# Attention of layers 0 and 1 as one stream of sixteen sequences, with the feed-forward between them in two halves among its units

### Which function is being tuned?

```
H, HD = 16, 8
# layer 0, attention: queries from norm(x), keys and values from ctx[b] (1444 rows)
S = q @ k.T * HD**-0.5 + mask                  # 16 heads, 100 x 1444 for each sequence b
x = x + tanh(g_xattn[0]) * (softmax(S) @ v @ Wo + bo)
# layer 0, feed-forward on the better half of the tokens of each sequence
h = norm(x); r = h @ w_router
y = (gelu(h @ W1 + b1) @ W2 + b2) * sigmoid(r) * (rank(r) < T // 2)
x = x + tanh(g_ffn[0]) * (h + y)
# layer 1, attention: queries from norm(x); one softmax over ctx[b] (keys and values by
# Wqkv_aux), another over the 100 own tokens (keys and values by Wqkv), joined by a head gate
x = x + tanh(g_xattn[1]) * (join(softmax(q @ ka.T) @ va, softmax(q @ k1.T) @ v1) @ Wo1 + bo1)
```

### What does the change do?

The two lists become one list over j = 0 to 15, sequence j of layer 0 for j below 8 and sequence j - 8 of layer 1 above. Maxima, keys, values and queries are prepared ahead across the border as within a layer. The work between the layers is cut in two halves of four sequences and each half into 21 steps, placed at given units: the first from unit 10 of sequence 4 to unit 23 of sequence 5, the second from unit 10 of sequence 8 to unit 23 of sequence 9. Those steps that need PSUM take slots of the same ring of three. From sequence 12 on, every other context is loaded into a second buffer and asked for earlier. GpSimd inverts the roots for the norms in its place in the list; the feed-forward's hidden layer lies in the buffer ctxk. The values of the key mask are placed behind the attention.

```diff
@@ -347,8 +348,19 @@
 
 
 
-        def attention_order(layer):
+        FEED_FORWARD_FROM = 10
+        FEED_FORWARD = [(0, "residual", None), (3, "variance", None), (6, "normalised", None), (8, "turn", "act"),
+                        (10, "route", "dve"), (12, "route_exp", None), (13, "hidden0", "act"), (15, "hidden1", "act"),
+                        (12, "rank0", None), (14, "rank1", None), (16, "rank2", None),
+                        (18, "out0", "dve"), (20, "out1", "dve"),
+                        (22, "centre", None), (24, "variance", None), (27, "normalised", None), (29, "turn", "act"),
+                        (31, "query", "dve"), (33, "own_key", "act"), (35, "own_value", "dve"), (37, "own_split", None)]
+
+
+
+        def attention_order():
             order, unweighed = [], []
+            last = 2 * B - 1
 
             def weigh():
                 order.append(("own_" * unweighed[0][0].startswith("own") + "weigh",) + unweighed.pop(0)[1:] + (None,))
@@ -362,22 +374,27 @@
             def use(kind, j, u, who):
                 order.append((kind, j, u, who))
 
-            order += [("keys", 0, 0, "act"), ("keys", 0, 1, "act")]
-            if layer == 0:
-                order += [("queries", 0, 0, None)]
-            order += [("parts", 0, 0, None), ("values", 0, 0, "act"), ("values", 0, 1, "act")]
-            if layer == 0:
-                order += [("mask", 0, 0, "act"), ("mask", 0, 1, "act")]
+            def feed_forward(units):
+
+                for h in range(2):
+                    for k, (at, kind, who) in enumerate(FEED_FORWARD):
+                        if units == 2 * NCH * (4 + 4 * h) + FEED_FORWARD_FROM + at:
+                            use(kind, h, k, who)
+
+            order += [("keys", 0, 0, "act"), ("keys", 0, 1, "act"), ("queries", 0, 0, None),
+                      ("parts", 0, 0, None), ("values", 0, 0, "act"), ("values", 0, 1, "act"),
+                      ("mask", 0, 0, "act"), ("mask", 0, 1, "act")]
             for m in range(MAXES):
                 use("max", 0, m, "dve")
                 if m == 12:
                     order += [("keys", 1, 0, "act"), ("keys", 1, 1, "act"), ("parts", 1, 0, None)]
             use("row", 0, 0, "dve")
-            placed, taken = 0, layer + 1
-            for j in range(B):
+            placed = 0
+            for j in range(last + 1):
+                layer = j // B
                 for u in range(2 * NCH):
                     ahead = -(-4 * (2 * NCH * j + u + LEAD) // 3)
-                    while placed < min(ahead, MAXES * (B - 1)):
+                    while placed < min(ahead, MAXES * last):
                         use("max", placed // MAXES + 1, placed % MAXES, "dve")
                         placed += 1
                     exp("exp", j, u)
@@ -389,42 +406,68 @@
                         exp("own_exp", j, u - 11)
                     if layer == 1 and u == 16:
                         use("own_sums", j, 0, None)
-                    if j + 1 < B and u in (1, 2):
+                    if j < last and u in (1, 2):
                         use("values", j + 1, u - 1, "act")
-                    if j + 2 < B and u in (6, 7):
+                    if j + 1 < last and u in (6, 7):
                         use("keys", j + 2, u - 6, "act")
-                    if j + 2 < B and u == 10:
+                    if j + 1 < last and u == 10:
                         use("parts", j + 2, 0, None)
-                    if j + 1 < B and u == 20:
+                    if j < last and u == 20 + layer:
                         use("row", j + 1, 0, "dve")
                     if j > 0 and u == LAG:
                         use("sums", j - 1, 0, None)
                     if j > 0 and u > LAG:
                         k, late_one = divmod(u - LAG - 1, 2)
-                        if k < taken + 2:
+                        if k < HEAD_STEPS[(j - 1) // B]:
                             use("taken" if late_one else "turned", j - 1, k, None)
+                    if (j, u) == (4, 7):
+                        use("prepare", 0, 0, None)
+                    feed_forward(2 * NCH * j + u)
             while unweighed:
                 weigh()
-            use("sums", B - 1, 0, None)
-            for k in range(taken + 2):
-                use("turned", B - 1, k, None)
-                use("taken", B - 1, k, None)
+            use("sums", last, 0, None)
+            for k in range(HEAD_STEPS[1]):
+                use("turned", last, k, None)
+                use("taken", last, k, None)
             return order
...
+        def context_of(j):
+
+            return int(j > B + 3 and j % 2 == 0)
+
+        def contexts_until(j):
+
+            return sum(context_of(i) == context_of(j) for i in range(j + 1))
+
+        turned_contexts = [ctxT, early]
+
+        rings = [Ring("a", 3, ORDER), Slots("a2", layer2_order())]
...
-            def stack_own_keys(b):
+                    sp.dma_start(stacks[j % 2][16 * r:16 * r + 16, :, k0:k1], kparts[:, part, k0:k1]
+                                 ).then_inc(sem(f"keys_stacked_{half}"), 16)
+
...
+            ring = rings[0]
+
+            def filled(*use):
+                sp.wait_ge(ring.full, ring.full_count(*use))
+
+            sp.wait_ge(sem("keys_split"), 1)
+            for half in range(2):
+                stack_keys(0, half)
+            filled("values", 0, 1)
+            load_context(1)
+            stack_queries(1)
+            sp.wait_ge(sem("keys_split"), 2)
+            stack_keys(1, 0)
+            stack_keys(1, 1)
+            place_shift(0, 0, 1)
+
+            for j in range(2 * B):
+                further = j + 2 < 2 * B
+                if further and j >= B + 2:
+                    filled("values", j, 1)
+                    if j == B + 2:
+                        filled("out1", 1, FF["out1"])
+                    load_context(j + 2)
+                if 0 < j < 2 * B - 1:
+                    filled("exp", j - 1, 2 * NCH - 1)
+                    stack_keys(j + 1, 1)
+                if j >= B:
+                    place_shift(1, j, j - B + 1)
+                if further:
+                    filled("values", j + 1, 1)
+                    if j < B + 2:
+                        load_context(j + 2)
+                    stack_queries(j + 2)
+                if j < 3:
+                    load_later(j)
+                if 3 <= j < 5:
+                    sp.wait_ge(sem("stages_by_dve"), STEP["key_mask_cleared"])
+                    load_key_masks(range(4 * j - 12, 4 * j - 8))
+                if further:
+                    sp.wait_ge(sem("keys_split"), j + 3)
+                    filled("exp", j, NCH - 1)
+                    stack_keys(j + 2, 0)
+                if j >= B and j + 1 < 2 * B:
+                    filled("own_exp", j, 1)
+                if B - 1 <= j < 2 * B - 1:
+                    stack_own_keys(j + 1)
+                if j + 1 < 2 * B:
+                    place_shift(0, j + 1, j + 2)
...
+                    elif kind == "turn":
+                        if u == FF["turn"]:
+                            pe.wait_ge(sem("halves_normalised"), 2 * j + 2)
+                        else:
+                            pe.wait_ge(sem("later_loaded"), LATER_LOADS)
+                            pe.wait_ge(sem("halves_normalised"), 2 * j + 1)
+                        for i in range(4):
+                            m = pe.transpose(bank(2 * s, D, HALF)[:, i * T:(i + 1) * T], xn[:, 4 * j + i, :], ident[0:T, 0:T])
+                        m.then_inc(ring.full, 1)
+                    elif kind == "route":
+                        pe.wait_ge(ring.emptied["act"], ring.emptied_count("turn", j, FIRST_TURN))
+                        mm(bank(2 * s, T, HALF), wr_bc[:, :], xnT[:, HALF_COLS[j]]).then_inc(ring.full, 1)
+                    elif kind in ("hidden0", "hidden1"):
+                        for k in range(2):
+                            f = 2 * int(kind == "hidden1") + k
+                            m = mm(bank(2 * s + k, 128, HALF), W["f0W1"][:, f * 128:(f + 1) * 128], xnT[:, HALF_COLS[j]])
+                        m.then_inc(ring.full, 1)
+                    elif kind in ("out0", "out1"):
+                        pe.wait_ge(ring.emptied["act"], ring.emptied_count("hidden1", j, FF["hidden1"]))
+                        for k in range(2):
+                            o = bank(2 * s, T, 2 * D)[:, k * D:(k + 1) * D]
+                            q = (2 * int(kind == "out1") + k) * T
+                            for f in range(4):
+                                mm(o, hidden0[:, f, q:q + T], W["f0W2"][:, f, :], start=f == 0, stop=False)
+                            m = mm(o, ones[0:1, 0:T], W["f0b2"][0:1, :], start=False)
+                        m.then_inc(ring.full, 1)
+                    elif kind in ("query", "own_key"):
+                        pe.wait_ge(ring.emptied["act"], ring.emptied_count("turn", j, FF["turn"]))
```

(175 more changed lines are left out.)

397 lines of the change are left out of this document (184 added, 213 removed).

### Where does the old version spend its time?

How to read it: one execution, slowest core, us unless ns; L and a number is a source line. 1 busy time by engine, 2 the same in 40 slices (tenths; PEclk the granted TensorE clock), 3 DMA queues, 4 the chain that set the end, 5 groups by cost and what they waited for, 6 DMA issues and landing times.

```text
span 2587.2 us, 44536 instructions
## 1 busy us (share of the span) xinstructions
PE 2151.9 (83%) x18344; PEld 1348.5 (52%) x18344; DVE 1562.2 (60%) x2322; ACT 1192.6 (46%) x2283; POOL 568.4 (22%) x201
## 2 busy tenths in 40 slices
PE   4799999747888896459999999999999997555488
PEld 2467666524656564234555555555555544333366
DVE  5665666345666673667686868686868473543421
ACT  1345554312555454136575656575757561111132
POOL 1100110011100010144444444444444230000000
PEclk7799999866999998578999999999999988576689
DMA  5445442033445430200000000000000000023100
GB/s 84 72 73 90 55 64 34 1 52 50 60 65 70 66 41 9 77 1 0 13 1 13 1 13 1 13 1 13 1 1 1 13 1 12 5 103 83 46 1 7
DMA packets 100209, 84.33 MB, mean 33 GB/s; under 512 B 43233, under 2 KB 95331, under 8 KB 99627
## 3 DMA queue, kind: packets, MB, share of 16 engines
q1 hardware_dynamic: 99146, 81.39, 18.4%
q10 hardware_dynamic: 864, 0.15, 0.1%
HBM read 41.78 MB, written 0.41 MB: 16 GB/s over the span
## 4 chain that ended last, share of the span: by engine, by line
PE 54%; DVE 24%; ACT 6%; issue 6%; DMA 5%; POOL 2%; SPq 1%; DVEq 0%; ACTq 0%; POOLq 0%
PE psum L596 52%; DVE M L1949 6%; DMA ctxT<-in_ctxT 4%; DVE n L1879 4%; DVE arena L1632 3%; ACT arena L1314 2%; DVE arena L1934 2%; POOL rk L1471 1%; DMA M<-arena 1%; ACT arena L1198 1%; DVE stat L1960 1%; ACT arena L1163 1%; ACT arena L1167 1%; DVE n L1880 1%; DVE M L1968 1%
## 5 line engine op out<-in xcount | busy, mean ns | idle before, releaser
L1198 ACT ACTIVATE arena<-psum 121x800 f32<-121x800 f32 (+2 forms) x400 | 334.8, 839 | 328.2 <-PE psum L596 324.4
L1471 POOL TENSOR_TENSOR rk<-n,exponents 121x16 f32<-121x16 f32 (+1 forms) x112 | 348.4, 3111 | 498.3 <-DVEq L1881 498.1
L1314 ACT ACTIVATE arena<-psum,rk 121x100 f32<-121x100 f32 (+2 forms) x1248 | 310.2, 362 | 70.8 <-POOL rk L1471 51.5
L1627 DVE CUSTOM_DVE_ANT_0 arena<-psum,arena 100x722 bf16<-100x722 f32 x256 | 225.3, 907 | 143.1 <-PE psum L596 137.9
L1632 DVE TENSOR_REDUCE arena<-psum 100x1 f32<-100x722 f32 x256 | 222.5, 904 | 146.3 <-PE psum L596 145.9
L596 PE MATMUL psum<-qeff,xkT 128*121 128x400 f32 (+2 forms) x832 | 299.4, 503 | 5.7 <-DVEq L1939 5.4
L596 PE MATMUL psum<-arena 121*9 121x100 f32 (+3 forms) x6928 | 282.5, 256 | 7.5 <-ACT arena L1390 4.8
L596 PE MATMUL psum<-late,xkT 128*121 128x512 f32 (+2 forms) x448 | 227.8, 634 | 6.0 <-DVEq L1939 2.7
L596 PEld LDWEIGHTS psum<-qeff,xkT 128*121 128x121 f32 (+2 forms) x832 | 149.8, 183 | 157.8 <-issue 115.5
L596 PEld LDWEIGHTS psum<-arena 121*9 121x9 f32 (+3 forms) x6928 | 180.6, 97 | 65.6 <-ACT arena L1390 9.3
L1983 DVE TENSOR_TENSOR arena<-arena,mB 121x1600 f32<-121x1600 f32 (+1 forms) x96 | 201.2, 2136 | 5.5 <-DVE xn L1893 1.7
(11 more groups left out here) (433 smaller groups left out, 3167.9 us busy)
## 6 DMA issues: line engine op xcount, KB each, us to landing
ctxT<-in_ctxT SPq DMA_DIRECT2D x25, 722.0 KB, 4.9
arena<-arena SPq DMA_DIRECT2D x48, 181.5 KB, 5.8
late<-arena SPq DMA_DIRECT2D x48, 181.5 KB, 5.9
arena<-arena SPq DMA_DIRECT2D x48, 179.5 KB, 7.3
late<-arena SPq DMA_DIRECT2D x48, 179.5 KB, 7.4
ctxk<-in_ctx SPq DMA_DIRECT2D x11, 665.5 KB
arena<-in_e_W SPq DMA_DIRECT2D x2, 2048.0 KB, 10.2
M<-arena SPq DMA_DIRECT2D x132, 12.5 KB
```

What stands on the lines that cost most here:

```text
L1198: act.activation(P3[0:r, d % PROBS, :].rearrange("p (a k) -> p a k", a=2), slot(s, r, GROUP), ACT.Exp).then_inc(ring.emptied["act"], 1)
L1314: i = act.activation(S_all[0:r, c, h * T:(h + 1) * T], bank(2 * s + k // 4, r, GROUP)[:, (k % 4) * T:(k % 4 + 1) * T], ACT.Copy, scale=rk[ ...
L1471: pool.tensor_tensor(rk[0:r, at, :], n2[0:r, at, :], exponents[0:r, 0, :], ALU.pow).then_inc(sem("a2_norms_inverted"), 1)
L1627: i = dve.tensor_tensor_reduce(masked[:, n % 2, :, :], slot(s, T, KQ), mask_rows[:, k0:k0 + 2 * KQ].rearrange("p (a k) -> p a k", a=2), 1. ...
```

### How fast was the old version?

| | |
|---|---|
| median of 3 runs | 2589.16 us (2585.77 to 2591.81) |
| the profiled execution | 2588.99 us, span 2587.2 us |
| TensorE busy | 2151.9 us, 83% |
| VectorE busy | 1562.2 us, 60% |
| ScalarE busy | 1192.6 us, 46% |
| GpSimd busy | 568.4 us, 22% |

### Faster or slower?

The edit saved 2.6% of the run time.

The changed kernel takes 2518.95 us (median of 4 runs, 2517.18 to 2526.6) against 2588.79 us (4 runs) for the kernel before: a ratio of 0.9736, 95% interval 0.9713 to 0.9759, about 70 us less. The profiled execution has a span of 2517.3 us beside 2587.2.

A forecast was written before the change was run, and what follows sets the result against it. The prediction took TensorE to bound the attention of either layer and nothing to bound the border between them; 140 - 55 - 21 + 5 = 69 us less gave 2520 us, 8 times in 10 between 2500 and 2546.

The forecast's parts named there:

- The border lasts 140 us: Between layers 0 and 1, from the last exponential at 477.45 us to layer 1's dense stream at 618.49: about 140 us.
- What remains of it is 55 us of TensorE work at full clock: Border work laid into the TensorE-bound stream: only its TensorE time remains, estimated at 55 us weighed by the clock.
- some 10 more up to 618: End of the border, after the windows from 480 to 600: some 10 us of TensorE work added to 64 us busy.
- The work has the full clock: Border work moved into the dense stream should now have full clock, where the border's windows had 0.79, 0.71 and 0.59.
- The 42 inserted steps stall the stream for 21 us: In the attention stream: about 0.5 us of stall for each of 42 inserted steps, three slots in strict order, 21 us.
- The second context buffer, the earlier order and the better start of layer 1 give 5 us together: Layer 1: part of 15.0 us of TensorE context waits goes, and the slow start goes; 5 us together.
- What follows layer 1 stays as it is: Behind layer 1: no change of time forecast.
- The way to the slower side: Inserted steps wait on other engines, stalling 2.5 us each, 105 us for 42: about 2609 us; slower by over 0.2%: 0.04.

### Why was the prediction right, and where its terms were not?

The forecast was 2520 us (2500 to 2546), the measured time 2518.95 us. The sum came out within about 1 us, but that closeness is luck: two of its terms were mis-sized by some 30 us each, in opposite directions, and made up for each other. The mechanism of the larger part, a border whose waits vanish when its work goes into a dense stream, was right.

The main cause of the 70 us is that the work between the layers left the place where all engines waited for one another. Before, TensorE was busy for 64 of the 120 us from 480 to 600, at a granted clock of 0.59 to 0.79. From the copy of the last sums of layer 0 to that of the first sums of layer 1 passed 200.05 us; in the changed kernel it is 62.5 us, little more than one cycle of the stream (a cycle is one sequence), and 83.8 us of the 137.5 come back in the cycles where the work now stands. With the second context buffer taken out again the changed kernel took 2536.03 us, so this part alone is worth 53.2 us of the 2589.23 that the kernel before took beside it (47 to 66 by the interval). The rest, 17.1 us, is the second buffer with its earlier loads; put alone into the kernel before, it gave 13.7 us.

The steps of the prediction, one by one:

- The border lasts 140 us, from the last exponential of layer 0 to the dense stream of layer 1. Right as read, from 477.45 to 618.49 us. Counted against clean cycles of 47.8 us, such as the changed kernel has in layer 1, the 200.05 us and the 53.1 us of the next sequence hold 157.5 us too many. The 17.5 us between the two lie in the slow start of layer 1's first two sequences; from 618.49 to 732.09 us TensorE waited 6.6 us for contexts and 5.0 us for stacked keys, and from 618.49 to 679.00 the clock was 0.89.
- What remains of it is 55 us of TensorE work at full clock. The size came out, but not by its working. It weighed 64 us by their clocks, which gives 44.7, and 55 is reached only with the "some 10 more up to 618" unweighed. Those were 7.53 us at a clock of 0.50 (the line below, length, busy time by engine, clock, DMA share, GB/s); weighed like the rest they are 3.8, and the same working gives 48.5 us. In the changed kernel it is 54.9, an estimate from the windows of the cycles and good to 1 or 2 us, as the clock is given in two digits. Layer 0's last four sequences take 236.6 us in place of 174.2. Of the 62.4 us more, 33.9 are the excess of the two cycles that hold the first half of the steps over two clean ones; the other 28.5 are for the keys, values and maxima of layer 1 (26.9 of them TensorE busy). The steps themselves are 26.4 us at full clock: the busy time of the cycles that hold them, weighed by their clock, less that of clean cycles, is 55.81 x 0.95 + 62.91 x 0.93 - 98.27 = 13.3 and 50.07 x 0.97 + 64.08 x 0.84 - 89.35 = 13.1. Why the border's own windows show some 6 us less stays open.

```profile
600.00:618.49 18.49, 7.53 (x21) 2.68 (x20) 10.38 (x16) 0.00 (x0) 0.00 (x0) 0.50 0.98 105
```

- The work has the full clock, "which it should now have". This step failed. In the four cycles with steps the clock was 0.95, 0.93, 0.97 and 0.84. TensorE's busy time grew by 45.3 us for work of 26.4, so by the same estimate 18.9 us went to the clock, and the forecast had nothing for it. Before two of the falls, to 0.69 from 320 to 330 us and to 0.55 from 630 to 640, TensorE had stood still for 4.6 us and 2.2 us behind VectorE.
- The 42 inserted steps stall the stream for 21 us, half a microsecond each. Mis-sized: the idle time of TensorE in these four cycles grew by 30.0 us (13.4 and 16.6), 0.7 us a step. Most of it is the wait that was forecast, for a PSUM slot that VectorE had not yet emptied, 12.3 us in the two cycles of either half, where two clean cycles have 0.5 and 2.5 us; in the second half there are 5.1 us of waits for contexts besides. Stall and clock together are 49 us where 21 were said.
- The second context buffer, the earlier order and the better start of layer 1 give 5 us together. This step failed in the other direction: 17.5 us for the first two sequences of layer 1 and 18.2 us for the next four, 35.7 together. For most of the 18.2 the cause is shown; the 17.5 were not taken apart by a run. With the buffer alone in the kernel before, the time fell by 13.7 us; with it alone undone in the changed kernel, it rose by 17.1. The prediction had read 15.0 us of TensorE waits on contexts and taken a part of them. But asked for earlier the contexts were there in all four cycles, and the 11.8 us of waits in them went to nothing; and the clock, at 0.97 in three of the four before, went to 1.00. The four cycles lost 12.4 us of idle and 5.8 us of busy time.
- "What follows layer 1 stays as it is". It took 2.9 us longer in the profiled execution, which is within what this part varies by (1579.1 and 1585.9 us in two other kernels with the same work there), and the start was 1.0 us shorter.

So the sum is 140 - 55 - 49 + 36 + 1 - 3 = 70 us, where 140 - 55 - 21 + 5 = 69 had been forecast.

- The way to the slower side, 2.5 us of stall for each step: it did not come, with most steps one to three units apart. With all 21 of a half in one place the kernel took 2541.47 us, 22.5 us more than spread, and TensorE waited 16.0 us in one cycle for the two norms. Even so it stayed 47.8 us faster than the kernel before, some 14 to 17 of them by the second buffer, as measured without the lumps.

What the steps cost beyond their arithmetic, 49 us, stays in part unexplained. The part of it that is clock and the part that is stall both shrink when the steps stand elsewhere: with all moved by four units, the second norm and what follows it by seven, and the preparation of the later layers by nine, the kernel took 2507.5 us, 11.5 us less for the same work. I held it to be the reason that three short VectorE instructions no longer ran into a long one of GpSimd, which had stretched them from 0.17 us to 1.92 to 2.73. But with only the preparation and the second norm moved these three were back at their usual length too, and the time was 2520.34 us; and the kernel of 2507.5 us has two such collisions of its own. Which places are good ones remains open.

### What carries over to other kernels?

Work that stands between two dense stretches is best priced in two parts: its arithmetic at full clock, which is quickly read from busy time weighed by the granted clock, and what inserting it costs, which here was nearly twice the arithmetic (49 us on 26). Here insertion brought 30.0 us of idle time, and the granted clock of the cycles around it went from 1.00 to between 0.84 and 0.97, another 18.9 us, so a price per step has to hold both. And when a diff carries a second change in its shadow, here a buffer for an input, count what it removes in full, wait and clock, before calling it small: it was a fifth to a quarter of the gain (13.7 to 17.1 of 70 us).

### What was not expected of the hardware?

- A short VectorE tensor_scalar that reads and writes SBUF (128x16, usually 0.17 us) took 2.73 us when it began 0.22 us after a GpSimd tensor_tensor of 2.92 us and ended with it, at 322.18 and 322.15 us; two more did the same (1.92 and 2.48 us). Reductions and copies that read PSUM ran beside this line of GpSimd at their usual length, at 560.83 us a copy of 0.28 us and behind it three reductions of 0.85 us each. The Trainium skill, page "SBUF — State Buffer", section "Who interferes with whom", says that tensor_scalar can take the port pair that VectorE shares with GpSimd, and that the one that comes second blocks until the other is done, while tensor_reduce never contends on this chip; by that rule, the trace agrees in all three cases.
- A tensor_tensor of two operands in SBUF (100x256) was stretched too, where it began inside a GpSimd tensor_tensor: 1.48 and 1.49 us instead of 0.43, in the kernel that had the steps moved by four units and more.
- Such blocks of VectorE can cost less than the runs here resolve: with the three gone the time was 2520.34 us (2513.47 to 2525.2) against 2518.95 (2517.18 to 2526.6), and the fastest kernel, 2507.5 us, has two.
- The clock can stay at half through a stretch in which TensorE is all but fully busy. In the changed kernel the granted clock is 0.55 from 630 to 640 us and 0.50, the lower of its two levels (1.2 GHz), from 640 to 650, with 9.70 and 10.00 us busy. In the 10 us before, TensorE was busy for 7.34 us and had a standstill of 2.17 us:

```profile
620.00:630.00 10.00, 7.34 (x84) 4.81 (x83) 7.80 (x10) 4.03 (x5) 2.93 (x1) 1.00 0.02 4
630.00:640.00 10.00, 9.70 (x104) 6.21 (x106) 5.70 (x9) 4.96 (x6) 4.52 (x2) 0.55 0.24 40
640.00:650.00 10.00, 10.00 (x98) 6.82 (x93) 4.95 (x6) 3.65 (x6) 0.29 (x1) 0.50 0.89 88
```
